# A new timetable for a four-layer graph network: the order in which each engine takes its steps is written anew

## The chip, the cores and the metric

The kernel runs on one core of a Trainium2 chip. Its time is the device time of one execution in microseconds (us), with all inputs and the output in HBM; the median of several executions is compared.

## What is computed

64 samples, each a graph of 256 nodes with 256 features in float32, pass through four layers. Each layer normalises (layer norm, then ReLU), attends over the graph and adds its result to the residual `x`:

```python
h = jnp.maximum(_layernorm(x, axis=-1), 0.0)   # ahead of every layer
x = x + _L0_gnn_ref(h, ...)   # graph attention: softmax(mask(leaky(f1 + f2))) @ (h W), ReLU
x = x + _L1_gnn_ref(h, ...)   # dense up (512), attention without mask, dense down, masked attention
x = x + _L2_gnn_ref(h, ...)   # graph attention, ELU
x = x + _L3_gnn_ref(h, ...)   # four-head attention q k v, output projection, layer norm
```

## The kernel before

All weights stay in SBUF. One sample's work is cut into 156 steps (`PARTS`), each bound to one engine: 40 on TensorE (PE), 52 on ScalarE (ACT), 50 on VectorE (DVE) and 14 on GpSimd (POOL). A step is named by its work and a number, as `turn_probs` 0. The number of a masked attention is its layer (0, 1 for the second attention of layer 1, 2), 3 stands for the attention without a mask.

`STARTS` gives each step a time. `timetable` takes it modulo `PERIOD` to get the place of the step within an engine's period, and divided by `PERIOD` to get the lag, that is how many periods after its first step a sample reaches it. So in one period an engine works for five samples, lag 0 to 4, each at another stage. `run` writes out 69 periods for every engine: the first four fill the pipeline and the last five drain it. The times themselves are not in the program. They set the order alone; an engine goes on as soon as the semaphores of its next instruction allow it, and whatever stands behind a waiting instruction in its queue waits too. Four lanes of buffers hold the samples in flight.

The steps that matter here, with the lines of their instructions:

- PE: transposes (`turn`, `turn_probs`, `turn_heads`, L842; `spread`, L905), plain products (`mix`, `out_project`, L817), and products of float32 numbers in two parts, high and low: `by_high` (L824, L825) is issued first and needs the high part, `by_low` (L830) needs the low one, which comes later. `down`, `rows`, `qk`, `mix_full`, `up`, `project`, `values` are built so.
- DVE: `normalise` (L692), `rows_low` (L648), `spread` 3 (L699 to L720), `leaky` (L727), `norm_low` (L628), `divide` (two reciprocals L733, two multiplies L736), `finish` 2 and 3 (L757 to L763), `probs_low` (L653), `hid_low` 1 (L635), `qk_low` (L660).
- ACT: `rows` (L531) copies each quarter of the attention's values out of PSUM, `hid_high` (L472), `add_f1` (L490), `exps` (L496), `turn_probs` (L502).
- POOL: `finish_full`, `hid_low`, `out` (L426, L430), `rstd` (L391, L393).

The PE order before, from the middle of a period on: `rows` 1, 2, 3 (lag 1), `turn` 3 (lag 3), `spread` 3 (lag 1), `mix` 1 (lag 2), `qk` 0 (lag 3), `turn_probs` 3 (lag 1), `qk` 1 (lag 3), `mix_full` 0 (lag 1), `turn_probs` 0 (lag 0), `values`, `mix_full` 1. What `turn_probs` 0 transposes is written by DVE's `divide` 0:

```python
for a in range(T):
    pe.wait_ge(probs_ready[g], nth(n, 4, 3 + a))
    tr = turn_tiles(banks[s][g == 3], probs[s][:, 0, :, :], a)
```

Its first pair of transposes waits for the first multiply of `divide`, its second pair for the second.

Of the kernel before, what the change touches and what calls it, by code (L numbers as in the profile page):

```python
# [48 lines left out]
def elu_parts(g):  # L49
# [33 lines left out]


STARTS = [
# [11 lines left out]
]  # L97
assert len(STARTS) == len(PARTS)

# [1009 lines left out]
```

## Time and profile before

| | |
|---|---|
| median of 3 runs | 2797.7 us (2794.54 to 2798.17) |
| the profiled execution | 2794.54 us, its span 2792.6 us |
| TensorE's mean granted clock | 0.989 of full speed |
| PE matmuls busy | 2703.8 us, 97% |
| weight loads (PEld) busy | 2479.6 us, 89% |
| DVE, ACT, POOL busy | 84%, 84%, 37% |

A PE matmul's end is modelled, and a matmul's start overlaps the end of the one before it, so a row's duration is longer than the time it takes from the engine. What an instruction costs is read from start to start.

### The profile page before, as it was taken

How to read it: one execution, taken by the hardware profiler on the slowest of the kernel's cores; microseconds unless marked ns; L12 is line 12 of the kernel's file. 1: busy time of each engine (PE TensorE's matmuls, PEld its weight loads, DVE VectorE, ACT ScalarE, POOL GpSimd, SP SyncE). 2: the span in 40 equal slices, each digit the busy share in tenths (PEclk: the TensorE clock that was granted, in tenths of full speed). 3: DMA queues.
4: the chain of work that ended last, by engine and by line, in shares of the span. 5: the costliest groups of instructions: out<-in, count | busy, mean ns of one | idle time of the engine just before them, and what ended most of it. 6: DMA issues, size and time to landing. Idle time of an engine off the chain costs nothing.

```text
span 2792.6 us, 58709 instructions
## 1 busy us (share of the span) xinstructions
PE 2703.8 (97%) x20992; PEld 2479.6 (89%) x20992; DVE 2348.9 (84%) x8054; ACT 2335.0 (84%) x6156; POOL 1046.8 (37%) x1298
## 2 busy tenths in 40 slices
PE   4899999999999999999999999999999999999986
PEld 3799999999999999999999999999999999999974
DVE  5688888888888888888888888888888888888874
ACT  3688888888888888888888888888888888888873
POOL 2333433433433333333333343343343343343332
PEclk8999999999999999999999999999999999999998
DMA  3000000000000000000000000000000000000000
GB/s 117 1 9 9 16 17 9 16 17 9 16 17 9 16 17 9 16 17 9 16 16 9 17 16 9 16 16 9 17 16 9 16 16 9 16 17 9 5 9 12
DMA packets 24594, 43.34 MB, mean 16 GB/s; under 512 B 3696, under 2 KB 6512, under 8 KB 24304
## 3 DMA queue, kind: packets, MB, share of 16 engines
q1 hardware_dynamic: 24304, 39.60, 4.3%
q8 instruction: 167, 2.74, 0.4%
q14 instruction: 123, 1.01, 0.1%
HBM read 22.81 MB, written 16.78 MB: 14 GB/s over the span
## 4 chain that ended last, share of the span: by engine, by line
PE 94%; DVE 3%; ACT 1%; POOL 1%; issue 1%; DMA 0%; POOLq 0%; SPq 0%; DVEq 0%
PE banks L830 18%; PE banks L824 18%; PE banks L825 17%; PE banks L817 16%; PE banks L842 13%; PE banks L1059 4%; PE banks L1040 4%; PE banks L905 2%; PE banks L1070 1%; PE banks L925 1%; DVE probs L692 0%; DVE probs_t L591 0%; DVE stat L677 0%; DMA probs_t<-in_L_gnn_a_dram 0%; POOL rstd L393 0%
## 5 line engine op out<-in xcount | busy, mean ns | idle before, releaser
L842 PE MATMUL banks<-ident,probs 128*128 128x128 f32 x3072 | 452.0, 277 | 43.0 <-DVE probs L692 31.2
L842 PEld LDWEIGHTS banks<-ident,probs 128*128 128x128 f32 x3072 | 352.1, 141 | 75.9 <-DVE probs L692 29.9
L391 POOL TENSOR_TENSOR var_eps<-mean_var,eps 128x2 f32<-128x2 f32 x256 | 60.7, 237 | 880.8 <-DVE mean_var L680 880.8
L817 PE MATMUL banks<-h_buf,probs_t 128*128 128x256 f32 x1536 | 377.2, 382 | 2.1 <-ACT probs_t L502 2.1
L409 POOL TENSOR_TENSOR hid_low<-hid_t,hid_high 128x512 fp32r<-128x512 f32 x128 | 165.3, 1292 | 455.0 <-ACT hid_high L472 455.0
L817 PEld LDWEIGHTS banks<-h_buf,probs_t 128*128 128x128 f32 x1536 | 273.6, 191 | 30.7 <-ACT probs_t L502 2.9
L824 PE MATMUL banks<-w_full_high,hid_high 128*128 128x258 f32 (+1 forms) x1024 | 268.9, 295 | 9.1 <-DVE w_full_low L598 8.9
L496 ACT ACTIVATE probs<-probs,shift 128x256 f32<-128x256 f32 x512 | 256.8, 510 | 8.4 <-DVE probs L727 0.2
L551 ACT ACTIVATE probs<-probs,top 128x256 f32<-128x256 f32 x512 | 254.3, 501 | 4.6 <-DVE top L777 4.6
L825 PE MATMUL banks<-w_full_low,hid_high 128*128 128x258 f32 (+1 forms) x1024 | 257.5, 283 | 0.0
L727 DVE SCALAR_TENSOR_TENSOR probs<-probs 128x256 f32<-128x256 f32 x512 | 197.9, 419 | 25.7 <-ACT probs L490 20.5
L531 ACT ACTIVATE h_full_high<-banks 128x256 fp32r<-128x256 f32 x256 | 98.2, 384 | 141.0 <-PE banks L830 134.2
L490 ACT ACTIVATE probs<-probs,h_buf 128x256 f32<-128x256 f32 x384 | 174.1, 506 | 45.0 <-DVE top L712 44.9
L398 POOL TENSOR_TENSOR hid_t<-hid_t,probs 128x512 f32<-128x512 f32 x128 | 164.7, 1287 | 125.0 <-DVE probs L748 125.0
L635 DVE TENSOR_TENSOR hid_low<-hid_t,hid_high 128x512 fp32r<-128x512 f32 x128 | 98.7, 771 | 129.0 <-ACT hid_high L472 129.0
L824 PEld LDWEIGHTS banks<-w_full_high,hid_high 128*128 128x128 f32 x1024 | 195.0, 190 | 9.5 <-issue 9.1
L777 DVE CUSTOM_DVE_ANT_0 probs<-banks,mask_far 128x256 f32<-128x256 f32 x512 | 186.6, 421 | 12.6 <-PE banks L1040 12.6
L825 PEld LDWEIGHTS banks<-w_full_low,hid_high 128*128 128x128 f32 x1024 | 194.7, 190 | 0.0
L393 POOL TENSOR_TENSOR rstd<-var_eps,minus_half 128x2 f32<-128x2 f32 x256 | 181.6, 709 | 20.0
L628 DVE SCALAR_TENSOR_TENSOR norm_low<-banks,norm_high 128x512 fp32r<-128x512 f32 x256 | 175.5, 686 | 9.3 <-ACT norm_high L458 5.9
L458 ACT ACTIVATE norm_high<-banks 128x512 fp32r<-128x512 f32 x256 | 151.4, 591 | 33.2 <-PE banks L842 29.9
L736 DVE TENSOR_SCALAR probs<-probs,inv 128x256 f32<-128x256 f32 x512 | 167.4, 369 | 0.0
(170 smaller groups left out, 9386.0 us busy)
## 6 DMA issues: line engine op xcount, KB each, us to landing
out_dram<-y_out SPq DMA_DIRECT2D x64, 256.0 KB, 2.1
x_even<-in_x_dram SPq DMA_DIRECT2D x32, 256.0 KB, 2.8
x_odd<-in_x_dram SPq DMA_DIRECT2D x32, 256.0 KB, 2.9
probs_t<-in_L_gnn_mlp_w_dram SPq DMA_DIRECT2D x2, 512.0 KB, 7.6
probs<-in_L_gnn_W_fc_dram SPq DMA_DIRECT2D x1, 1024.0 KB, 8.9
y_out<-in_L_gnn_W_dram SPq DMA_DIRECT2D x2, 256.0 KB, 5.6
probs_t<-in_L_gnn_a_dram SPq DMA_DIRECT2D x2, 256.0 KB, 6.7
hid_t<-in_L_gnn_a_fc_dram SPq DMA_DIRECT2D x1, 512.0 KB, 9.3
```

Of the source, the lines that this page charges most:

```text
L393: pool.tensor_tensor(rs[:, :], ve[:, :], minus_half[:, :], ALU.pow).then_inc(rstd_ready[l], 1)
L490: act.activation(probs[s][:, 0, t, :], src, ACT.Identity, bias=f1).then_inc(scores_ready[g], 1)
L496: act.activation(probs[s][:, 0, t, :], probs[s][:, 0, t, :], ACT.Exp, bias=shift[s][:, 0, t:t + 1], accum_out=sums[s][:, 0, t:t + 1]).then ...
L551: ex = act.activation(probs[s][:, h, t, :], probs[s][:, h, t, :], ACT.Exp, bias=top[s][:, h, t:t + 1], scale=-1.0, accum_out=sums[s][:, h, ...
L628: dve.scalar_tensor_tensor(out=wide(norm_low[s]), in0=banks[s][l == 1][:, :], scalar=0.0, in1=wide(norm_high[s]).bitcast(F32), op0=ALU.max ...
L727: dve.scalar_tensor_tensor(out=row, in0=row, scalar=SLOPE[g], in1=row, op0=ALU.mult, op1=ALU.max)\
L777: return dve.tensor_tensor_reduce(probs[s][:, h, t, :], banks[s][h % 2][:, t * NODES:(t + 1) * NODES], mask_far[:, t, :], 1.0, -LEAST, ALU ...
L817: mm = pe.matmul(out, a, b, start=(k == 0), stop=(k == len(lhs) - 1))
L824: pe.matmul(out, a, b, start=(first and k == 0), stop=False)
L825: pe.matmul(out, *((a_low, b) if late == "rhs" else (a, b_low)), start=False, stop=False)
L830: mm = pe.matmul(out, *((a, b_low) if late == "rhs" else (a_low, b)), start=False, stop=(k == len(lhs) - 1))
L842: tr = pe.transpose(bank[:, b * 2 * P + a * P:b * 2 * P + (a + 1) * P], src[:, a, b * P:(b + 1) * P], ident[:, :])
```

## The change

The list `STARTS` gets new numbers. `PERIOD`, the steps, their instructions, their waits and their buffers stay. Only the order in each engine's queue differs, and where a step moves across the border of a period its lag changes by one with it.

```diff
 STARTS = [
-    41, 8764, 1913, 5853, 12245, 5373, 16806, 18097, 19259, 21787, 7768, 25951, 14253, 26748, 19027, 37229, 34314,
-    39093, 39208, 40630, 41310, 44112, 42187, 45202, 52235, 45343, 49924, 55202, 58576, 58229, 61786, 60839, 63663,
-    50444, 67237, 69141, 71646, 55197, 70693, 58416, 73614, 70877, 74493, 58866, 72296, 75021, 59910, 59950, 73444,
-    60595, 73512, 62125, 77612, 76217, 65990, 79331, 82256, 77711, 81770, 79010, 76469, 83413, 79310, 82624, 84257,
-    84551, 85437, 89028, 89043, 88955, 96202, 90137, 88808, 89528, 96973, 97339, 92999, 92493, 98795, 93561, 104496,
-    94292, 114677, 114234, 119937, 118527, 121099, 107575, 112223, 114379, 119628, 125796, 127385, 123195, 127562,
-    128444, 129247, 130063, 133554, 133235, 141009, 133458, 142337, 136839, 144492, 147672, 153134, 152533, 155459,
-    139962, 156548, 142520, 159577, 146336, 161546, 146740, 193653, 162971, 161355, 149163, 165794, 167452, 162684,
-    155951, 165711, 170426, 161946, 166425, 170792, 170341, 168990, 172281, 169607, 172624, 173756, 171799, 174097,
-    177074, 174838, 175647, 175338, 179357, 177389, 180463, 177635, 181141, 177907, 185673, 179499, 179222, 182577,
-    182111, 182141, 198574, 192301, 217521,
+    0, 10202, 4218, 11287, 10073, 7582, 15895, 14120, 16026, 24058, 13964, 17103, 15079, 20861, 19898, 31926, 29534,
+    40488, 36357, 42118, 44086, 44071, 45921, 49434, 45347, 47167, 53289, 53666, 58206, 55496, 56119, 56800, 56357,
+    55365, 63786, 60617, 69186, 57994, 60778, 59156, 69207, 61628, 69632, 60012, 65011, 73255, 60334, 62888, 69014,
+    63625, 70152, 64493, 76593, 70346, 65970, 78873, 81510, 73930, 73312, 74572, 74631, 78122, 74987, 76690, 80055,
+    81553, 87667, 88892, 90159, 87013, 94447, 87655, 90365, 93829, 95084, 95216, 98836, 94738, 98438, 95877, 99952,
+    97189, 107704, 101974, 119482, 113509, 114349, 108490, 109218, 114697, 113022, 119332, 125996, 119966, 123364,
+    130342, 123961, 129716, 137660, 135433, 135387, 135510, 141195, 137849, 145077, 142946, 147213, 145746, 145825,
+    144613, 148972, 145620, 151945, 146169, 155225, 148283, 188362, 159752, 156113, 151751, 164680, 167062, 161690,
+    158657, 162011, 168870, 159120, 160538, 170040, 166151, 165449, 173368, 168098, 167570, 174676, 172125, 172780,
+    177013, 173473, 174249, 177695, 176801, 180255, 177085, 180284, 177602, 183735, 181137, 183862, 180687, 189252,
+    184748, 185565, 199151, 192704, 214542,
 ]
```

Sorted as `timetable` does it, this moves the following.

- PE: `spread` 2 goes ahead of `turn` 1; `up` 0 ahead of `spread` 1; `turn_probs` 2 ahead of `out_project`; `mix` 2 ahead of `project` 0; `turn_probs` 1 from behind `rows` 0 to ahead of it, and `spread` 0 from ahead of `rows` 0 to behind it; `turn_probs` 0 from behind `mix_full` 0 to ahead of `qk` 0, five places earlier: ..., `turn` 3, `spread` 3, `mix` 1, **`turn_probs` 0**, `qk` 0, `turn_probs` 3, `qk` 1, `mix_full` 0, `values`, `mix_full` 1.
- DVE, first part of a period. Before: `hid_low` 1, `stats` 1, `normalise` 1, `head_inv`, `stats` 0, `down_low`, `spread` 2. After: `hid_low` 1, `stats` 1, `stats` 0, `head_inv`, `normalise` 1, `down_low`, `spread` 2.
- DVE, second part. Before: `rows_low` 3, `spread` 3, `leaky` 3, `norm_low` 3, `divide` 3, `divide` 0, `finish` 2, `probs_low`, `qk_low` 0, `finish` 3. After: `rows_low` 3, `spread` 3, `norm_low` 3, `leaky` 3, `divide` 0, `finish` 2, `divide` 3, `finish` 3, `probs_low`, `qk_low` 0. Behind these, `finish_full` 0 moves ahead of `normalise` 2, and `mix` 0 from ahead of `finish_full` 1 to behind `scores` 1. Earlier in the period, `divide` 2 moves ahead of `spread` 1 and `spread` 0 behind `rows_low` 0.
- ACT: `hid_high` 2 moves ahead of `turn` 2, `hid_high` 3 from behind `scores` 2 to ahead of it; `add_f1` 1 behind `up` 0; `turn_probs` 1 ahead of `project` 0; `add_f1` 0 behind `rows` 1; `turn_probs` 3 ahead of `qk` 0.
- POOL: `beta` goes ahead of `hid_low` 0, and `rstd` 4 behind `finish` 0 and 1.

## Rows read from the trace of the kernel before

**Rows 1.** The page, part 1: busy time of each engine, share, instructions.
```profile
PE 2703.8 (97%) x20992; PEld 2479.6 (89%) x20992; DVE 2348.9 (84%) x8054; ACT 2335.0 (84%) x6156; POOL 1046.8 (37%) x1298
```

**Rows 2.** Busy time by stretch, with granted clock, in the steady part.
```profile
600.00:1000.00 400.00, 399.85 (x3148) 367.87 (x3148) 347.11 (x1199) 349.17 (x923) 154.98 (x192) 1.00 0.05 15
```

**Rows 3.** The chain that ended last, once a period: start, length, what.
```profile
247.45 1.88 PE banks L1059 x16
...
2001.66 1.88 PE banks L1059 x16
```

**Rows 4.** PE in order of time, `down` 0: start, length, line, operands.
```profile
1202.04 0.28 PE L825 MATMUL banks<-hid_high,w_down_low 128*128 128x256 f32 x1
1202.34 0.72 PE L830 MATMUL banks<-hid_low,w_down_high 128*128 128x256 f32 x4
1202.90 0.28 PE L824 MATMUL banks<-hid_high,w_down_high 128*128 128x256 f32 x1
```

**Rows 5.** PE in order of time, `qk` 0, `turn_probs` 3, `qk` 1, `mix_full` 0.
```profile
1228.37 0.28 PE L825 MATMUL banks<-norm_high,w_q_low 128*128 128x256 f32 x1
1228.54 0.50 PE L830 MATMUL banks<-norm_low,w_q_high 128*128 128x256 f32 x2
1228.88 0.28 PE L824 MATMUL banks<-norm_high,w_q_high 128*128 128x256 f32 x1
...
1229.59 0.60 PE L842 MATMUL banks<-ident,probs 128*128 128x128 f32 x4
...
1230.38 0.28 PE L825 MATMUL banks<-norm_high,w_k_low 128*128 128x256 f32 x1
1230.50 0.39 PE L830 MATMUL banks<-norm_low,w_k_high 128*128 128x256 f32 x2
1230.73 0.28 PE L824 MATMUL banks<-norm_high,w_k_high 128*128 128x256 f32 x1
...
1231.80 0.28 PE L825 MATMUL banks<-probs_high,h_full_low 128*128 128x256 f32 x1
1231.99 0.50 PE L830 MATMUL banks<-probs_low,h_full_high 128*128 128x256 f32 x2
1232.33 0.28 PE L824 MATMUL banks<-probs_high,h_full_high 128*128 128x256 f32 x1
```

**Rows 6.** Waits of the weight loads from 250 to 2600 us: total, times, longest.
```profile
PEld banks L842 <- DVE probs L692: 12.3, 56, 0.2
```

**Rows 7.** PE in order of time: first matmuls of `rows` 3 and of `qk` 0.
```profile
1223.75 0.29 PE L824 MATMUL banks<-w_full_high,hid_high 128*128 128x256 f32 x1
...
1227.93 0.37 PE L824 MATMUL banks<-norm_high,w_q_high 128*128 128x256 f32 x1
```

**Rows 8.** DVE in order of time, `rows_low` 3 to `probs_low`, same period.
```profile
1225.80 0.42 DVE L648 TENSOR_TENSOR h_full_low<-banks,h_full_high 128x256 fp32r<-128x256 f32 x1 [0.30 <-ACT h_full_high L531]
1226.14 0.41 DVE L699 TENSOR_REDUCE top<-banks 128x1 f32<-128x256 f32 x1
...
1227.10 0.79 DVE L727 SCALAR_TENSOR_TENSOR probs<-probs 128x256 f32<-128x256 f32 x2
1227.81 0.68 DVE L628 SCALAR_TENSOR_TENSOR norm_low<-banks,norm_high 128x512 fp32r<-128x512 f32 x1
1228.40 0.44 DVE L733 RECIPROCAL inv<-sums 128x1 f32<-128x1 f32 x2
...
1229.28 0.22 DVE L733 RECIPROCAL inv<-sums 128x1 f32<-128x1 f32 x2
1229.47 0.62 DVE L736 TENSOR_SCALAR probs<-probs,inv 128x256 f32<-128x256 f32 x2
1230.00 0.41 DVE L757 SCALAR_TENSOR_TENSOR probs<-probs,banks 128x256 f32<-128x256 f32 x1
...
1231.25 0.68 DVE L653 TENSOR_TENSOR probs_low<-banks,probs_high 128x512 fp32r<-128x512 f32 x1
```

**Rows 9.** PE in order of time, `mix` 2 in the drain.
```profile
2715.30 1.99 PE L817 MATMUL banks<-h_buf,probs_t 128*128 128x256 f32 x8 [0.69 <-ACT probs_t L502]
```

## The prediction

> **What bounds the kernel now.** I read the busy table first: PE 97%, DVE and ACT 84% each [rows 1]. Then the stretches: in the steady part PE's matmuls fill 399.85 of 400 us at the full granted clock (the 2.4 GHz level), while DVE and ACT are busy 347 and 349 us [rows 2]. So no other engine is short of time, and PE's queue sets the pace. The chain that ended last shows the pace: the same group of 16 matmuls starts at 247.45 and at 2001.66 us, 42 periods apart, so a period is 1754.21 / 42 = 41.77 us [rows 3].
>
> A reader who stops at "PE is full" would say that an order can change nothing, since the same matmuls are issued. That busy time cannot be trusted here: the durations overlap, so a short hold between two matmuls shows no idle time. The starts do show it. I went through one period of PE start by start and looked for distances over the usual 0.12 us of a two-part matmul. There are four holds, each once a period:
>
> - `down` 0, at its first `by_low`: 0.30 us from the last `by_high` instead of 0.12, and 0.56 for the four that follow instead of 0.48: 0.25 us [rows 4]. It waits for `hid_low`.
> - `turn` 1, second pair: 12.3 us in 56 times, 0.22 us [rows 6]. It waits for `normalise` 1.
> - `qk` 0 at `by_low`: 0.17 and 0.34 us, where `qk` 1, which waits for nothing, has 0.12 and 0.23: 0.16 us [rows 5]. It waits for `norm_low` 3.
> - `mix_full` 0 at `by_low`: 0.19 and 0.34 instead of 0.12 and 0.23: 0.18 us [rows 5]. It waits for `probs_low`.
>
> Together 0.81 us of 41.77, or 1.9%. Without any hold the period would be about 40.96 us. What counts is thus which holds the new order takes away and which it makes.
>
> **What the new order takes away.** The matmuls are the same and the number of places where transposes hand over to two-part matmuls is ten in both orders, so PE's bare work stays; I take 0.00 and keep 0.1 us a period either way for the new neighbours.
>
> - `down` 0: `hid_high` 3 no longer stands behind `scores` 2 on ACT, `hid_high` 2 no longer behind `turn` 2, and DVE reaches `finish_full` 0 earlier. `hid_low` 1 needs all three. Each of those passed steps is longer than the 0.25 us to be gained. Gone: -0.25.
> - `turn` 1: it now comes after `spread` 2 on PE; POOL's `out`, which stands ahead of `rstd` 1, starts earlier with the chain just named; `stats` 0 fills DVE's wait. Gone: -0.22.
> - `qk` 0: `norm_low` 3 now goes ahead of `leaky` 3, which took 1227.10 to 1227.81, 0.71 us [rows 8]. The hold is 0.16. Gone: -0.16.
> - `mix_full` 0: this one is doubtful. Two steps that stood behind `probs_low` on DVE, `finish` 3 among them, now stand ahead of it, 1.25 us more if it is priced as `finish` 2 (1230.00 to 1231.25) [rows 8]. But PE comes later too, by the hold below and by `turn_probs` 0, which it now does first. These nearly cancel; I get 0.2 us to spare. Gone: -0.18, with 0 as the other bound.
>
> Sum: -0.81, and no better than that; at worst, if `turn` 1 and `mix_full` 0 keep theirs, -0.41.
>
> **What it adds.** `turn_probs` 0 moves five places up, to where `qk` 0 stands now. There PE arrives at 1227.93 us in the coordinates of the old period, 4.18 us after `rows` 3 began [rows 7]. What it transposes comes from `divide` 0. DVE does that step behind `rows_low` 3, `spread` 3, `norm_low` 3 and `leaky` 3, and `rows_low` 3 cannot begin before ACT has copied the end of PE's `rows` 3: it starts at 1225.80, after an idle wait of 0.30 for just that [rows 8]. So PE itself starts this chain, each period anew, and no idle time elsewhere can absorb it. Step by step, starts from [rows 8]: `rows_low` 3 at 1225.80, `spread` 3 at 1226.14, 0.96 us to the next step, `norm_low` 0.59 (1227.81 to 1228.40), `leaky` 0.71, which brings `divide` 0 to 1228.40. Its first multiply starts 0.19 us in (1229.28 to 1229.47) and ends, at half of 0.62 and a little, 0.35 later: 1228.94. Against 1227.93 that is 1.0 us; about 0.1 comes off because part of the 0.96 and the 0.71 was waiting for ACT, which `norm_low` now covers. I take +0.9, restart included. Bounds: 0.7 (every short wait in the chain covered) and 1.1 (none, and 0.1 for the restart as in [rows 5]). In the old order `turn_probs` 0 stood 4 us later and waited for nothing.
>
> Next in line is `turn_probs` 3. Its first multiply follows that of `divide` 0 by `divide` (0.72, 1229.28 to 1230.00) and `finish` 2 (1.25), 1.97 us [rows 8]. PE needs 0.35 for `turn_probs` 0 and 1.66 - 0.16 = 1.50 for `qk` 0 [rows 5], 1.85 and up to 0.1 for the held second pair. Short by 0 to 0.1, plus a restart: +0.1, bounds 0 and 0.25.
>
> Other moved waits I price at nothing, each by its cover: `turn_probs` 2 behind `divide` 2 (0.2 us to spare), `spread` 0 behind `project` on ACT (0.2), `turn_inv` behind `turn_heads` 3 on ACT (0.1). These margins are estimates from adding up the same kind of starts. If one fails by another 0.2 us it costs that each period, 12 us in all.
>
> **The sum.** -0.81 + 0.9 + 0.1 = +0.19, rounded to +0.2 us a period: 41.97. The pipeline is full in 61 of 69 periods: +12 us. In the drain, where nothing hides latency, `turn_probs` 2 goes ahead of `out_project`, so ACT's copy runs beside `out_project` and most of a wait of 0.69 us goes away, twice [rows 9]; `norm_low` and `finish` in better order and `stats` 0 ahead of `normalise` 1 in the fill give about as much again: -3 us, bounds 0 and -6. The profiled execution took 2794.5 us: 2794.5 + 12 - 3 = 2803.5. It is 3.2 below the median of its runs, so I forecast **2807 us** against 2797.7, +0.3%. A measurement of this kernel tells about 0.2% (5.6 us) from no change.
>
> The Trainium skill (Perfetto Trace Analysis, Identifying the Most-Contended Engine) says that matmul busy time is a poor measure of how near TensorE is to its limit and that the busy share of the weight loads should be read in its place. Here that share is 367.87 of 400 us, 92%, against 99.96% for the matmuls [rows 2]. Read as headroom it is 3.3 us a period, so by it an order that fed PE better could end some 200 us lower; by the starts only 0.81 us a period is lost to waiting.
>
> **The rivals.**
>
> 1. Forecast: four holds go, a bigger one comes at `turn_probs` 0, and perhaps a small one at `turn_probs` 3 or at a thin margin. 2803 to 2826 us. Chance 0.63.
> 2. The hold at `turn_probs` 0 is 0.7 and `turn_probs` 3 is free: -0.81 + 0.7 = -0.1 a period, or a little more than that with the drain; within 0.2%, 2792 to 2803 us. For it: DVE starts overlap by nearly 0.1 us each. Against it: the rows already are starts. Chance 0.22.
> 3. Faster. `turn_probs` 0 finds its data. This needs a DVE chain from `rows_low` 3 to the first multiply of about 2.6 us instead of the 3.0 or 3.1 counted above, and only below 2.1 us would the hold be gone. At 0.5 us of hold: 61 x -0.3 - 3 = -21, 2776 us; without any: 61 x -0.8 - 3 = -52, 2746 us. Against it speaks that the four steps ahead of `divide` 0 are all in its queue and all need this period's `rows` 3 or cannot be passed. Chance 0.11. Beside it stands a faster case of another kind, PE's weight loads closer together, 92% of the span becoming more [rows 2], up to 3.3 us a period and thus down to about 2600 us; I see no place where the new order would load weights sooner, so its chance is 0.02. It is the headroom that the Trainium skill's page (Perfetto Trace Analysis) would have one look for.
> 4. Slower by more: the old holds at `mix_full` 0 and `turn` 1 stay, too: +0.4 more a period, 2831 us. Chance 0.02, as both have other cover.
>
> Range: from rival 2's lower half to the forecast's upper end, **2791 to 2826**. Faster 0.14, same 0.21, slower 0.65.
>
> **What would show it.** In the profile after: a period of 41.9 to 42.1 us in the chain; PE, until now without idle time, waiting about 0.9 us on L842 for DVE's multiply (L736) once a period; the starts of `down` 0, `qk` 0 and `mix_full` 0 at 0.12 us throughout; no wait of L842 for L692 in the weight loads; DVE's `rows_low` 3 still waiting for ACT and everything from there to `divide` 0 back to back. It is wrong if `turn_probs` 0 starts right behind `mix` 1, if a hold appears at a place that I priced at nothing, or if the matmuls themselves stand closer or wider at their new neighbours.

## The result, and the profile after

The new order is slower: 2880.24 us (median of 4 runs, 2879.7 to 2880.88) against 2797.89 for the kernel before on the same chip, ratio 1.0294, 95% interval 1.0282 to 1.0306. The forecast was 2807 us, range 2791 to 2826: the direction was right, the size far off. The profiled execution's span is 2874.8 us, 82 more than before. The mean granted clock is 0.988 (0.989 before), so the time is not in the clock.

The busy times and one steady stretch of the kernel after; the columns are those of [rows 1] and [rows 2]:

```profile
PE 2711.0 (94%) x20992; PEld 2480.1 (86%) x20992; DVE 2512.7 (87%) x8054; ACT 2324.6 (81%) x6156; POOL 1032.9 (36%) x1298
```

```profile
600.00:1000.00 400.00, 388.28 (x3042) 357.13 (x3041) 359.82 (x1159) 333.79 (x890) 147.18 (x187) 1.00 0.04 13
```

PE is no longer full: 388 of 400 us instead of 399.85 [rows 2]. VectorE has the same 8054 instructions as before and is busy 164 us more [rows 1], some 2.6 us a sample. Keep this in mind: it is the first sign of the cause.

The chain that ended last; start, length, what:

```profile
248.69 1.88 PE banks L1059 x16
...
2018.80 1.88 PE banks L1059 x16
```

41 periods lie between: 1770.11 / 41 = 43.17 us a period, against 41.77 [rows 3]. That is 1.41 us more, by 61 full periods 86 us; the span grew by 82, so fill and drain gained about 4.

Where on PE? First its waits, from 250 to 2600 us; total, times, longest:

```profile
PEld banks L842 <- DVE probs L736: 46.6, 54, 0.9
PEld banks L842 <- DVE probs L692: 30.4, 54, 0.6
PE banks L830 <- DVE hid_low L635: 18.8, 54, 0.4
```

Three places, each once a period (54 times). L736 is `divide`, the forecast's hold at `turn_probs` 0. L692 is `normalise`, L635 is `hid_low` 1. The starts on PE in one period say which steps these are; start, length, line, operands:

```profile
1214.23 0.28 PE L824 MATMUL banks<-w_full_high,hid_high 128*128 128x256 f32 x1
...
1218.27 0.38 PE L925 MATMUL banks<-ident,low_t 128*128 128x128 f32 x2
1219.28 0.70 PE L842 MATMUL banks<-ident,probs 128*128 128x128 f32 x4 [0.62 <-DVE probs L736]
...
1220.30 0.39 PE L830 MATMUL banks<-norm_low,w_q_high 128*128 128x256 f32 x2
1220.53 0.28 PE L824 MATMUL banks<-norm_high,w_q_high 128*128 128x256 f32 x1
...
1223.70 0.40 PE L830 MATMUL banks<-probs_low,h_full_high 128*128 128x256 f32 x2
1223.94 0.28 PE L824 MATMUL banks<-probs_high,h_full_high 128*128 128x256 f32 x1
...
1228.50 0.44 PE L842 MATMUL banks<-ident,probs 128*128 128x128 f32 x2
1229.26 0.44 PE L842 MATMUL banks<-ident,probs 128*128 128x128 f32 x2 [0.32 <-DVE probs L692]
...
1235.53 0.28 PE L825 MATMUL banks<-hid_high,w_down_low 128*128 128x256 f32 x1
1236.16 0.72 PE L830 MATMUL banks<-hid_low,w_down_high 128*128 128x256 f32 x4 [0.35 <-DVE hid_low L635]
1236.71 0.28 PE L824 MATMUL banks<-hid_high,w_down_high 128*128 128x256 f32 x1
```

- `rows` 3 starts at 1214.23, `turn_probs` 0 at 1219.28: 5.05 us, where the step behind `mix` 1 came 4.18 us after `rows` 3 [rows 7]. The last transposes of `mix` 1 (L925) start at 1218.27; at 0.11 us each, their usual distance, `turn_probs` 0 would follow at 1218.49. It is 0.79 us late. The restart and the second pair add 0.10, so the hold is 0.89 us. This one was forecast.
- `qk` 0 at `by_low`: 0.23 us for two, not 0.34 [rows 5]. `mix_full` 0: 0.24, not 0.34. Both holds are gone, as forecast.
- The transposes of `turn` 2 (1228.50): the second pair starts 0.76 us after the first, where 0.22 is usual. A new hold of 0.54 us, which the forecast doesn't name. The weight loads have only this one row for L692, so the hold of `turn` 1 [rows 6] is gone, as forecast.
- `down` 0 (1235.53): 0.63 us from the last `by_high` to the first `by_low` instead of 0.12, then 0.55 for four. Together 0.59. In the old order it was 0.25 [rows 4]. It was to go and more than doubled.

### The profile page after: what moved, and what is told of

Its sections match the earlier page's. It is cut to its first block, busy times and chain, and to the rows that moved or that the text cites. A ratio compares the mean times of both kernels' runs of the same rounds, so it can differ in the third digit from the quotient of the medians.

```text
span 2874.8 us, 58709 instructions
## 1 busy us (share of the span) xinstructions
PE 2711.0 (94%) x20992; PEld 2480.1 (86%) x20992; DVE 2512.7 (87%) x8054; ACT 2324.6 (81%) x6156; POOL 1032.9 (36%) x1298
## 4 chain that ended last, share of the span: by engine, by line
PE 68%; DVE 28%; ACT 2%; issue 1%; POOL 1%; DMA 0%; POOLq 0%; SPq 0%; DVEq 0%
PE banks L830 13%; PE banks L824 12%; PE banks L825 12%; PE banks L817 12%; PE banks L842 10%; DVE probs L692 5%; PE banks L1059 4%; DVE hid_low L635 3%; DVE probs L777 3%; DVE probs L727 3%; DVE h_full_low L648 2%; PE banks L1040 2%; DVE h_buf L769 2%; PE banks L905 1%; DVE probs L748 1%; DVE y_out L692 1%
## 5 line engine op out<-in xcount | busy, mean ns | idle before, releaser
L842 PE MATMUL banks<-ident,probs 128*128 128x128 f32 x3072 | 461.9, 280 | 106.0 <-DVE probs L692 52.4
L842 PEld LDWEIGHTS banks<-ident,probs 128*128 128x128 f32 x3072 | 343.8, 141 | 161.5 <-DVE probs L736 64.4
L391 POOL TENSOR_TENSOR var_eps<-mean_var,eps 128x2 f32<-128x2 f32 x256 | 53.5, 209 | 935.8 <-DVE mean_var L680 935.8
L777 DVE CUSTOM_DVE_ANT_0 probs<-banks,mask_far 128x256 f32<-128x256 f32 x512 | 185.8, 417 | 39.0 <-PE banks L1040 39.0
L398 POOL TENSOR_TENSOR hid_t<-hid_t,probs 128x512 f32<-128x512 f32 x128 | 170.9, 1335 | 118.3 <-DVE probs L748 118.3
L393 POOL TENSOR_TENSOR rstd<-var_eps,minus_half 128x2 f32<-128x2 f32 x256 | 190.7, 745 | 20.0
L463 ACT ACTIVATE hid_t<-banks,b_up 128x256 f32<-128x256 f32 x256 | 107.5, 471 | 90.3 <-PE banks L830 82.4
L478 ACT ACTIVATE h_buf<-banks 128x258 f32<-128x258 f32 x384 | 135.0, 396 | 44.2 <-PE banks L830 44.2
```

Of the source, the lines that this page charges most:

```text
L393: pool.tensor_tensor(rs[:, :], ve[:, :], minus_half[:, :], ALU.pow).then_inc(rstd_ready[l], 1)
L777: return dve.tensor_tensor_reduce(probs[s][:, h, t, :], banks[s][h % 2][:, t * NODES:(t + 1) * NODES], mask_far[:, t, :], 1.0, -LEAST, ALU ...
L842: tr = pe.transpose(bank[:, b * 2 * P + a * P:b * 2 * P + (a + 1) * P], src[:, a, b * P:(b + 1) * P], ident[:, :])
```

## What VectorE and GpSimd do at the two places

Their rows in the kernel after, around `turn` 2 and `down` 0 (first VectorE, then GpSimd):

```profile
1227.51 1.70 DVE L692 TENSOR_SCALAR probs<-x_even,mean_var,rstd 128x256 f32<-128x256 f32 x2
...
1233.41 0.42 DVE L777 CUSTOM_DVE_ANT_0 probs<-banks,mask_far 128x256 f32<-128x256 f32 x1
...
1234.42 1.59 DVE L635 TENSOR_TENSOR hid_low<-hid_t,hid_high 128x512 fp32r<-128x512 f32 x1
...
1227.67 1.38 POOL L398 TENSOR_TENSOR hid_t<-hid_t,probs 128x512 f32<-128x512 f32 x1 [1.51 <-DVE probs L748]
...
1232.81 1.29 POOL L426 TENSOR_TENSOR y_out<-y_out,gamma_b 128x512 f32<-128x512 f32 x1
1234.18 1.29 POOL L430 TENSOR_TENSOR y_out<-y_out,x_even 128x512 f32<-128x512 f32 x1
```

`normalise` 2 is two instructions of 0.41 us each. Here the second takes 1.37, and ends at 1229.21, just behind GpSimd's `finish_full` 0 (L398), which runs from 1227.67 to 1229.05. `hid_low` 1 (L635), 0.69 us when it is alone, takes 1.59: it begins 0.24 us behind the second instruction of `out` (L430) and outlasts it by 0.54. An instruction of VectorE that reads PSUM (L777, operand `banks`) takes its usual 0.42 us in the middle of `out`'s first instruction. So VectorE isn't slowed in general; some of its instructions stand still while GpSimd works, and the standing counts as busy time. That is where the 164 us come from: in 64 samples the long `normalise` 2 makes some 62 us and the longer `hid_low` 1 some 47; about 60 more are a 2-element instruction of `spread` 2, shown in the last section, and L736 gives back 6.

The Trainium skill (SBUF — State Buffer, Who interferes with whom) says that VectorE and GpSimd share a pair of SBUF ports as an exclusive lock: a VectorE instruction with two SBUF inputs, or one such as `tensor_scalar` in a mode that uses both ports, and a GpSimd instruction that reads SBUF don't run side by side; whichever comes first holds the pair to its end. This trace agrees, with 0.41 against 1.37 us and 0.69 against 1.59 us. In which mode `tensor_scalar` (L692) ran, the trace doesn't show.

It could have been read in the kernel before (VectorE, then GpSimd, near `down` 0 and `turn` 1):

```profile
1201.35 0.85 DVE L635 TENSOR_TENSOR hid_low<-hid_t,hid_high 128x512 fp32r<-128x512 f32 x1 [0.66 <-ACT hid_high L472]
...
1204.31 1.18 DVE L692 TENSOR_SCALAR probs<-x_odd,mean_var,rstd 128x256 f32<-128x256 f32 x2 [1.23 <-POOL rstd L393]
...
1200.35 1.30 POOL L426 TENSOR_TENSOR y_out<-y_out,gamma_b 128x512 f32<-128x512 f32 x1
1201.72 1.62 POOL L430 TENSOR_TENSOR y_out<-y_out,x_even 128x512 f32<-128x512 f32 x1
...
1204.61 0.73 POOL L414 TENSOR_TENSOR down_low<-low_t,down_high 128x256 fp32r<-128x256 f32 x1 [0.33 <-ACT down_high L537]
```

There `hid_low` 1 arrived near the end of `out`'s first instruction, went in between the two, and GpSimd's second one stood instead (1.62 us, against 1.29 in the kernel after). And `normalise` 1 took 1.18 beside `down_low`, where a pair takes 0.73.

**Theory.** The new order has VectorE do `finish_full` 0 ahead of `normalise` 2. That releases GpSimd's `finish_full` 0 just as `normalise` 2 starts. And `hid_low` 1 now starts a little behind `out`'s second instruction instead of a little ahead of it. **Rivals.** `normalise` 2 and `hid_low` 1 are slow for another reason in the new order (operands late, ScalarE); or the loss is mostly that of `turn_probs` 0, which moves everything behind it.

## Experiments

In the kernels whose diff shows step names, only numbers in `STARTS` differ, so that the named queue has the order shown; a step's lag follows its place. Every ratio is to the kernel before, run on the same chip, with its 95% interval; periods are from starts of the same matmul.

| kernel | us | ratio | period |
|---|---|---|---|
| after | 2880.2 | 1.0294 [1.0282, 1.0306] | 43.17 |
| `normalise` 2 first | 2808.8 | 1.0050 [1.0035, 1.0065] | 42.03 |
| `out` moved | 2850.1 | 1.0196 [1.0181, 1.0212] | 42.64 |
| middle back | 2840.4 | 1.0161 [1.0146, 1.0176] | 42.54 |
| `divide` 0 first | 2880.4 | 1.0304 [1.0287, 1.0321] | 43.17 |
| the first three together | 2786.0 | 0.9965 [0.9953, 0.9977] | 41.64 |
| these, ScalarE's `turn` 2 first | 2795.6 | 0.9989 [0.9980, 0.9998] | 41.73 |
| these, `beta` later | 2833.9 | 1.0126 [1.0111, 1.0140] | 42.35 |
| before, swap alone | 2900.2 | 1.0370 [1.0353, 1.0387] | 43.44 |
| before, `out` moved | 2794.9 | 0.9993 [0.9984, 1.0002] | 41.67 |
| before, `out` moved, `finish` 2 later | 2857.9 | 1.0221 [1.0206, 1.0237] | 42.71 |
| after, GpSimd in pieces | 2810.9 | 1.0047 [1.0031, 1.0062] | 42.07 |
| pieces and middle back | 2791.2 | 0.9983 [0.9974, 0.9992] | 41.72 |

**One swap undone.**

```diff
 DVE (after): ..., values,
-finish_full 0, normalise 2, scores 0, ...
+normalise 2, finish_full 0, scores 0, ...
```

> The changed kernel with one DVE swap undone: normalise 2 goes ahead of finish_full 0 again. The changed kernel's period is 43.17 us, and in it the second instruction of normalise 2 takes 1.37 us instead of 0.41, which holds turn 2 on PE for 0.54 us. Theory (a DVE instruction of this kind stands still while a POOL instruction runs): normalise 2 now runs before POOL's finish_full 0 starts, both of its instructions take 0.41, the hold at turn 2 is gone: 0.54 less a period, 42.6 us. DVE's hid_low 1 then arrives 0.5 us earlier, while the first of POOL's two out instructions runs; if it gets in between the two, its 1.59 us fall to 0.9 and the hold at down 0 (0.59) goes too: 42.0 us, some 2813 us in all; if not, 42.6 and some 2845 us. Rival (normalise 2 is late because its input, or PE, is late): the second instruction stays at 1.37 us or PE waits as long elsewhere, 43.2 us, 2880 us.

Measured 2808.8 us, period 42.03. `normalise` 2 and GpSimd's `finish_full` 0 in this kernel:

```profile
1365.79 0.73 DVE L692 TENSOR_SCALAR probs<-x_odd,mean_var,rstd 128x256 f32<-128x256 f32 x2
1366.43 0.68 DVE L748 SCALAR_TENSOR_TENSOR probs<-probs,banks 128x512 f32<-128x512 f32 x1
...
1367.19 1.27 POOL L398 TENSOR_TENSOR hid_t<-hid_t,probs 128x512 f32<-128x512 f32 x1 [2.12 <-DVE probs L748]
```

The pair takes 0.73 again, since GpSimd starts 0.7 us behind it. The hold at `turn` 2 is gone, and so is that at `down` 0: with everything shifted, `hid_low` 1 (0.78 us) gets in between `out`'s two instructions again. One swap on VectorE is worth 1.14 of the 1.41 us.

**`out` moved away.**

```diff
 POOL (after):
-..., hid_low 0, finish 0, ..., finish_full 1, out, rstd 1
+..., hid_low 0, out, finish 0, ..., finish_full 1, rstd 1
```

> The changed kernel with POOL's out moved from between finish_full 1 and rstd 1 to behind hid_low 0 of the next period (lag 5). Theory: hid_low 1 on DVE took 1.59 us because out's second instruction was running; now it takes about 0.7, the hold at down 0 (0.59 us) goes, the hold at turn 2 stays: 42.6 us a period, some 2845 us. Rival (hid_low 1 is late because ACT's hid_high 3 or DVE's own queue is late): the hold at down 0 stays within 0.2 us of 0.59, 43.0 to 43.2 us, 2870 to 2880 us.

Measured 2850.1 us, period 42.64. VectorE's order is that of the kernel after, yet `hid_low` 1 takes

```profile
1350.18 0.68 DVE L635 TENSOR_TENSOR hid_low<-hid_t,hid_high 128x512 fp32r<-128x512 f32 x1
```

and the hold at `down` 0 is gone; that at `turn` 2 stays at 0.54. A move on GpSimd alone makes an instruction of VectorE fast, so neither its operands nor ScalarE were the cause. At `out`'s new place `hid_low` 0 takes 0.97 instead of 0.69 and a multiply of `divide` 1 takes 1.36 instead of 0.34, which costs PE no more than 0.03 us (at `rows` 2) here.

**The middle of the period in its old order.**

```diff
 PE (after):
-..., mix 1, turn_probs 0, qk 0, turn_probs 3, qk 1, mix_full 0, values, ...
+..., mix 1, qk 0, turn_probs 3, qk 1, mix_full 0, turn_probs 0, values, ...
```

VectorE's steps from `rows_low` 3 to `stats` 2 and ScalarE's beside them also have their old order.

> The changed kernel with the middle of the period as before on three engines: turn_probs 0 behind mix_full 0 on PE, the old DVE order from spread 3 to stats 2, the old ACT order from add_f1 3 to mix_full 1. Theory: the holds at turn_probs 0 (0.97) and turn_probs 3 (0.14) go, those at qk 0 (0.16) and mix_full 0 (0.18) come back, the two holds with POOL stay: 42.4 us a period, some 2833 us. If the middle were the whole cause of the 1.41 us, the period would come back to 41.8, some 2798 us.

Measured 2840.4 us, period 42.54. The holds at `turn_probs` 0 and 3 are gone, `qk` 0 and `mix_full` 0 have theirs again (0.16, 0.17). `down` 0 fell to 0.29, `turn` 2 grew to 0.92, since PE now comes there sooner. So the early `turn_probs` 0 costs about what was forecast: the middle gives back 0.63 us a period, where its four terms of the forecast (+0.9, +0.1, -0.16, -0.18) make 0.66. It is not the main loss.

**`divide` 0 as early as it can be.**

```diff
 DVE (after): ..., rows_low 3, spread 3,
-norm_low 3, leaky 3, divide 0, finish 2, divide 3
+divide 0, norm_low 3, leaky 3, finish 2, divide 3
```

> The changed kernel with divide 0 put right behind spread 3 on DVE, ahead of norm_low 3 and leaky 3. Theory (the DVE chain from rows_low 3 to divide 3 is what binds, and turn_probs 0 only shows part of it): turn_probs 0 no longer waits, turn_probs 3 now waits about 1 us instead of 0.14, the period stays at 43.1, 2875 us. Rival (the place of divide 0 alone is the fault): 0.97 less, 42.2 us, some 2821 us.

Measured 2880.4 us, period 43.17, the same as after. `turn_probs` 0 finds its data, but `turn_probs` 3 is now held 1.0 us. The chain that starts with PE's `rows` 3 is one hold in whichever order VectorE serves the two.

**The three together.** `normalise` 2 first, `out` moved and the middle back, as in the diffs above.

> The changed kernel with three of its moves undone at once: `normalise` 2 ahead of `finish_full` 0 on DVE, POOL's `out` moved away from `hid_low` 1, and the middle of the period in its old order. Theory (GpSimd holds up VectorE at two places, and the early `turn_probs` 0 costs the rest): none of the four extra holds is left, `down` 0 and `turn` 1 run free, and only the two old ones at `qk` 0 (0.16) and `mix_full` 0 (0.18) stay: about 41.3 us a period and about 2770 us, below the kernel before. Rival (the three do not add up because what one undoes another brings back, or a fourth cause in the new order is hidden behind them): 41.8 us or more, 2795 us or more.

Measured 2786.0 us: 0.35% below the kernel before, but 16 us above what was expected. None of the four extra holds is left. But `turn_inv`, which had 0.1 us to spare by the forecast, is now held (PE, then ScalarE):

```profile
1408.43 0.65 PE L830 MATMUL banks<-w_gat_high,down_low 128*128 128x258 f32 x4
1409.16 0.63 PE L1070 MATMUL banks<-ident,norm_t 128*128 128x128 f32 x4
...
1407.91 1.10 ACT L557 ACTIVATE probs_t<-banks 128x512 f32<-128x512 f32 x2
```

The fourth of the first row starts at about 1408.79, so L1070 is 0.25 us later than the usual 0.12; ScalarE's `turn_heads` 3 (the second of L557) ends at 1409.01, just ahead of it. The list of moves ahead of the prediction isn't whole here: on ScalarE `project` 4 also goes ahead of `scores` 2, `scores` 3 ahead of `project` 5 and `turn_inv` ahead of `project` 2, and none of these was undone.

**ScalarE's `turn` 2 first, then `beta` later.** Two attempts to mend that:

```diff
 ACT (the three together): ..., mix_full 1,
-hid_high 2, turn 2, scores 0, ...
+turn 2, hid_high 2, scores 0, ...
```

> The kernel with the three moves undone (normalise 2 first, out moved, middle back), and ScalarE's `hid_high` 2 behind `turn` 2 again, as in the kernel before. In the three-moves kernel PE's `turn_inv` is held 0.25 us by ScalarE's `turn_heads` 3, and ScalarE is back to back from `hid_high` 2 (which waits for GpSimd's `finish_full` 0) to there. Theory: with `turn` 2 done in that wait, the ScalarE chain starts about 0.3 us sooner, the hold goes, and the period falls from 41.64 to about 41.4 us, about 2771 us. Rival (the hold moves on to `hid_high` 3, `hid_low` 1 and `down` 0, or ScalarE starts no sooner): 41.6 us or more, 2784 us or more.

```diff
 POOL (the kernel just described): down_low, rstd 0,
-beta, hid_low 0, out, ...
+hid_low 0, beta, out, ...
```

> The kernel just described, and GpSimd's `beta` behind `hid_low` 0 again, as in the kernel before. Theory: the 2-element instruction of `spread` 2 that takes 1.1 us beside `beta` falls to 0.16 us; that it gains nothing or up to 0.1 us a period, since no matmul is held by it: 41.3 to 41.4 us, 2765 to 2771 us. Rival (`out`, pushed 1.3 us later, meets other VectorE steps that read SBUF, and `rows` 3 is held as in the kernel with `out` moved alone): 41.6 us or more, 2784 us or more.

Both times it was the rival's time that came out. With `turn` 2 first the hold at `turn_inv` is 0.28 us and another of 0.07 appears ahead of it: 2795.6 us. With `beta` later the 2-element instruction of `spread` 2 falls to 0.16 us as expected. But `out`, pushed back, makes GpSimd late for `finish` 0; VectorE's `stats` 3 waits for that 1.21 us instead of 0.52, comes late to `rows_low` 0, and PE's `rows` 2 (not `rows` 3, as the rival had it) is held about 0.6 us: 2833.9 us. What would free `turn_inv` stays open.

**The swap alone, in the kernel before.**

```diff
 DVE (before): ..., values,
-normalise 2, finish_full 0, scores 0, ...
+finish_full 0, normalise 2, scores 0, ...
```

> The kernel before with one swap: DVE does `finish_full` 0 ahead of `normalise` 2. Theory: GpSimd's `finish_full` 0 then runs beside `normalise` 2, whose second instruction takes about 1.4 us instead of 0.4, and the transposes of `turn` 2 that wait for it are held 0.5 to 0.9 us a period; the holds at `down` 0 (0.25) and `turn` 1 (0.22) may go as `finish_full` 0 is earlier. Net between 0 and +0.7 us a period: 2795 to 2840 us, with the hold at `turn` 2 in the starts either way. Rival (the slow `normalise` 2 comes from something else in the new order): its second instruction stays at 0.4 us, `turn` 2 has no hold, and the time is that of before or 15 to 30 us less.

Measured 2900.2 us, period 43.44: the swap alone is worse than the whole change. VectorE, GpSimd and PE at the two places:

```profile
1409.78 1.69 DVE L692 TENSOR_SCALAR probs<-x_odd,mean_var,rstd 128x256 f32<-128x256 f32 x2
1409.94 1.38 POOL L398 TENSOR_TENSOR hid_t<-hid_t,probs 128x512 f32<-128x512 f32 x1 [0.98 <-DVE probs L748]
...
1373.60 1.29 POOL L430 TENSOR_TENSOR y_out<-y_out,x_even 128x512 f32<-128x512 f32 x1
1373.63 1.81 DVE L635 TENSOR_TENSOR hid_low<-hid_t,hid_high 128x512 fp32r<-128x512 f32 x1 [0.66 <-ACT hid_high L472]
...
1375.58 0.71 PE L830 MATMUL banks<-hid_low,w_down_high 128*128 128x256 f32 x4 [0.98 <-DVE hid_low L635]
```

`normalise` 2 behaves as expected and `turn` 2 is held 0.9 us. The expectation for `down` 0 was wrong in the same way as the forecast: `hid_low` 1 now starts 0.03 us behind `out`'s second instruction, takes 1.81 us, and `down` 0's hold grows from 0.25 to 1.20 us instead of going. Against the start of `out`'s first instruction, `hid_low` 1 came 1.00 us later in the kernel before and 1.40 us later here: 0.4 us in the arrival decide between 0.85 and 1.81.

The Trainium skill (SBUF — State Buffer, Who interferes with whom) puts it as "Issue order, not op shape, decides who blocks". The rows agree: where `hid_low` 1 was first, GpSimd's instruction took 1.62 us instead of 1.29; where it was second, `hid_low` 1 took 1.81.

**`out` moved in the kernel before, and `finish` 2 later.**

```diff
 POOL (before):
-..., rstd 4, finish 0, ..., finish_full 1, out, rstd 1
+..., rstd 4, out, finish 0, ..., finish_full 1, rstd 1
```

> The kernel before with one move: GpSimd's `out` goes behind `rstd` 4, away from VectorE's `hid_low` 1 and `normalise` 1. Theory: GpSimd reaches `rstd` 1 and the steps behind `out` 2.6 us sooner, `hid_low` 1 has no neighbour on GpSimd, and the holds at `down` 0 (0.25) and `turn` 1 (0.22) go: about 41.3 us a period, about 2770 us, faster than both kernels. Rival (these two holds have another cause, such as ACT's `hid_high`): they stay, 41.75 us a period and 2795 us.

Measured 2794.9 us, no difference from before. Of the named holds that at `turn` 1 went and that at `down` 0 fell from 0.25 to 0.10, 0.36 us together. But `out` now stands beside `hid_low` 0, and a new wait is in the list of waits; behind it stand VectorE's and GpSimd's rows in order of time:

```profile
PEld banks L824 <- DVE h_full_low L648: 12.6, 57, 0.2
```

```profile
1298.47 0.99 DVE L635 TENSOR_TENSOR hid_low<-hid_t,hid_high 128x512 fp32r<-128x512 f32 x1 [1.37 <-ACT hid_high L472]
...
1300.70 0.62 DVE L720 SCALAR_TENSOR_TENSOR shift<-neg_top 128x2 f32<-128x2 f32 x1
...
1298.99 1.63 POOL L430 TENSOR_TENSOR y_out<-y_out,x_even 128x512 f32<-128x512 f32 x1
1300.58 0.73 POOL L403 TENSOR_TENSOR x_odd<-x_odd,probs 128x256 f32<-128x256 f32 x1
```

`hid_low` 0 takes 0.99 instead of 0.69, which costs VectorE's queue only 0.11 us, as it stood idle for a moment behind that step in the kernel before. The larger loss is at L720, a 2-element instruction of `spread` 0: it takes 0.62 instead of 0.16, beside GpSimd's `finish` (L403), which `out` has pushed back. The lateness runs on through VectorE's queue to `rows_low` 1, and PE's `rows` 3 is held 0.26 us. The collision was moved, not removed. With one more move on top,

```diff
 DVE (before, out moved): ..., divide 0,
-finish 2, probs_low, qk_low 0, ...
+probs_low, finish 2, qk_low 0, ...
```

> The kernel before with two moves: `out` on GpSimd behind `rstd` 4, and `finish` 2 on DVE behind `probs_low` 3, which gives `probs_low` 3 the place it needs ahead of `mix_full` 0. Theory (short holds on PE are all that an order can win): the hold at `mix_full` 0 (0.18) goes as well, about 41.1 us a period and 2760 us. Rival: `finish` 2 or `qk_low` 0 then come too late for a step behind them, a hold of 0.2 us or more appears there, and the time is 2770 us or more.

the rival won by far: 2857.9 us. The hold at `mix_full` 0 falls from 0.17 to 0.09 us, but VectorE's `qk_low` 0 and `values` are now late, and PE's `values` and `scores` 0 wait for them:

```profile
PEld banks L824 <- DVE q_low L660: 33.7, 55, 0.6
PEld banks L1040 <- DVE h_buf L769: 32.1, 55, 0.6
```

**GpSimd's instructions in pieces.** The order is that of the kernel after; only the size of GpSimd's instructions differs.

```diff
 def finish_full(half, s, n, before):
-    both = slice(2 * half, 2 * half + 2)
     pool.wait_ge(full_elu, nth(n, 2, 1 + half))
-    pool.tensor_tensor(hid_t[s][:, both, :], hid_t[s][:, both, :], probs[s][:, 2 + half, :, :], ALU.add)\
-        .then_inc(full_sum, 1)
+    for h, t in ((hid_t[s][:, 2 * half + t, :], t) for t in range(T)):
+        added = pool.tensor_tensor(h, h, probs[s][:, 2 + half, t, :], ALU.add)
+    added.then_inc(full_sum, 1)
```

and the same by tile in both instructions of `out`.

> The changed kernel, same order, with GpSimd's `finish_full` and `out` each issued by tile: two instructions of 128x256 where there was one of 128x512 (0.73 us each where one of that size is seen, against 1.29). Theory A (VectorE is held until the GpSimd instruction that runs ends, and then gets in ahead of the next): the second instruction of `normalise` 2 takes 0.7 to 0.9 us instead of 1.37 and `hid_low` 1 at most 1.1 instead of 1.59, the holds at `turn` 2 (0.54) and `down` 0 (0.59) go or nearly go, about 42.1 to 42.4 us a period, 2813 to 2832 us. Theory B (GpSimd keeps the upper hand until it has no instruction left): both pieces hold VectorE, 1.4 us or more at both places, 43.2 us a period or more, 2880 us or more.

Measured 2810.9 us, period 42.07: Theory A, just below its range. VectorE and GpSimd at the two places:

```profile
1370.02 1.15 DVE L692 TENSOR_SCALAR probs<-x_odd,mean_var,rstd 128x256 f32<-128x256 f32 x2
1370.18 1.58 POOL L398 TENSOR_TENSOR hid_t<-hid_t,probs 128x256 f32<-128x256 f32 x2 [1.51 <-DVE probs L748]
...
1334.32 1.05 DVE L635 TENSOR_TENSOR hid_low<-hid_t,hid_high 128x512 fp32r<-128x512 f32 x1
1334.90 1.77 POOL L430 TENSOR_TENSOR y_out<-y_out,x_even 128x256 f32<-128x256 f32 x2
```

`normalise` 2's pair takes 1.15 instead of 1.70: it waits for the first piece only. `hid_low` 1 takes 1.05 instead of 1.59: it gets in ahead of L430, whose two pieces then take 1.77 us, where the two of L427 before them take 1.44. The holds at `turn` 2 and `down` 0 are gone but for 0.04 us, and 1.1 of the 1.41 us a period with them, although nothing was reordered and GpSimd has more instructions. The hold at `turn_probs` 0 stays.

**Pieces and the middle back.** The last kernel with the old middle order of PE, VectorE and ScalarE.

> The changed kernel with GpSimd's `finish_full` and `out` in pieces by tile and the middle of the period in its old order (`turn_probs` 0 behind `mix_full` 0); the other moves of the change stay. Theory: all four extra holds of the changed kernel are gone without a move that makes another collision; `qk` 0 (0.16) and `mix_full` 0 (0.18) stay. 41.3 to 41.5 us a period, 2765 to 2778 us, faster than both kernels. Rival (ScalarE's chain behind `hid_high` 2 holds `turn_inv` 0.25 us or more, as in the kernel with three moves undone, or `finish_full` in pieces makes it later): 41.6 us or more, 2785 us or more.

Measured 2791.2 us, 0.17% below the kernel before: the rival's number, but not by its mechanism. `turn_inv` isn't held. `down` 0 and `turn` 1 are free. But PE comes to `turn` 2 some 0.7 us sooner than with the early `turn_probs` 0, and the wait of `normalise` 2 for one piece then shows again:

```profile
PEld banks L842 <- DVE probs L692: 22.2, 56, 0.4
```

## Why the forecast was wrong

By its own steps, in us a period; measured are means of start-to-start distances from 250 to 2600 us, rounded:

| step | forecast | measured |
|---|---|---|
| `down` 0 | -0.25 | +0.33 |
| `turn` 1 | -0.22 | -0.20 |
| `qk` 0 | -0.16 | -0.16 |
| `mix_full` 0 | -0.18 | -0.17 |
| `turn_probs` 0 | +0.9 | +0.89 |
| `turn_probs` 3 | +0.1 | +0.13 |
| `turn` 2 | not named | +0.54 |
| PE's bare work, the rest | 0 | +0.04 |
| sum | +0.19 | +1.41 |

- **Right:** the four holds that PE's starts show, three of them as removable, and the chain from `rows` 3 to `divide` 0, sized from starts on VectorE to within a few hundredths of a microsecond. `divide` 0 moved earlier gained nothing, which confirms that this chain, not one step's place, sets the hold. Fill and drain gave 4 us, where 3 were forecast. The forecast's sign rests on this chain: had `down` 0 and `turn` 2 come out as forecast, the period would have grown by about 0.3 us.
- **Failed: "`down` 0 ... Gone: -0.25."** The step counted what `hid_low` 1 waits for, and that did come sooner: it starts without a wait in the kernel after. But it took the instruction's own length for fixed. It takes 1.59 us beside `out`, and the step came out at +0.33. Moving `out` alone takes the hold away.
- **Failed: "Other moved waits I price at nothing."** The swap of `finish_full` 0 and `normalise` 2 was seen as a gain (`finish_full` 0 earlier, for `down` 0). What it does to `normalise` 2 isn't in the list of moved waits at all; it was put at nothing without a reason, as if that step took the same time wherever it stands. Measured: +0.54 us at `turn` 2, the hold "at a place that I priced at nothing" by which the prediction itself said that it would be wrong. Undoing the swap alone gives back 1.14 us, and making it alone in the kernel before costs 1.67.
- **The rivals:** none held this case. The fourth, slower by more, had old holds stay; they went. No weight loads came closer together: their share of the steady stretch fell from 92% [rows 2] to 89%.

Both failures are one: every duration was read off as a constant of the instruction, while an order on five engines also decides what runs beside what. Rows of the kernel before showed two lengths for instructions of the same line and size (0.41 and 0.86 us for L692, 0.69 and 0.85 for L635; on GpSimd, L430 took 1.62 where other instructions of 128x512 took 1.29), and the forecast priced none of the long ones.

Of the 1.41 us, the shares do not simply add. The three undone together give 1.53, singly 1.14, 0.53 and 0.63, or 2.30. `normalise` 2 first frees `down` 0 as well, which `out` moved also does, so that hold is counted twice; and with all three a new hold appears at `turn_inv`.

## What to carry to other kernels

When an order changes, list for each moved step of VectorE what will run beside it on GpSimd, and the other way round, and price it by the slow form of the instruction as well; one line's shortest, middle and longest durations show quickly whether such a form exists. Work on GpSimd that can't be kept away from VectorE's critical instructions may be better issued in small pieces, as a held instruction then waits for one piece only. Here two pieces of `finish_full` took 1.43 us where one instruction took 1.29, and the time still fell by 2.4%, from 2880.2 to 2810.9 us. And a move that takes such a collision off one step puts it on another, so look for the new neighbours before counting the gain.

## What the runs showed of the hardware

The durations of three lines of VectorE in the kernel after, from 600 to 2600 us (shortest, middle, longest in ns):

```profile
L692 DVE TENSOR_SCALAR probs<-x_even,mean_var,rstd x186: 403/408/1375, 610.1 to 2596.4; 128x256 f32<-128x256 f32 x186
L635 DVE TENSOR_TENSOR hid_low<-hid_t,hid_high x93: 691/694/1605, 603.3 to 2589.3; 128x512 fp32r<-128x512 f32 x93
L716 DVE SCALAR_TENSOR_TENSOR neg_top<-top,h_buf x139: 160/161/1107, 608.5 to 2594.5; 128x2 f32<-128x2 f32 x139
```

The longest L716 of one period, in `spread` 2, and GpSimd's `beta` beside it:

```profile
1197.16 1.11 DVE L716 SCALAR_TENSOR_TENSOR neg_top<-top,h_buf 128x2 f32<-128x2 f32 x1
1196.95 1.30 POOL L421 TENSOR_TENSOR x_even<-x_even,beta_b 128x512 f32<-128x512 f32 x1
```

Not the amount of data but the GpSimd instruction beside it sets the long form: L716 works on 2 elements a partition and takes 1.11 us beside `beta`, 1.30 us long, instead of 0.16. An instruction that was held ends 0.02 (L716), 0.16 (`normalise` 2) or 0.54 us (`hid_low` 1) behind the GpSimd instruction, so part of its own work comes after the release. In the steady part of this kernel four lines of VectorE ever take a long form, L635, L692, L716 and L736, each time beside a GpSimd instruction of 128x256 or more. None of the lines that read PSUM does: L777 stays between 0.41 and 0.43 us, although nearly half of its instructions begin while GpSimd works. Nor does L677, which reads one operand from SBUF. The profile books the standing as busy time of VectorE: 164 us with not one instruction more.
